# Feed-forward and rotation low parts moved between engines, loads on one queue, branch turned round, in an attention and feed-forward kernel

**Profile.** How to read it: one execution, slowest core, us unless ns; L and a number is a source line. 1 busy time by engine, 2 the same in 40 slices (tenths; PEclk the granted TensorE clock), 3 DMA queues, 4 the chain that set the end, 5 groups by cost and what they waited for, 6 DMA issues and landing times.

```text
span 527.3 us, 10589 instructions
## 1 busy us (share of the span) xinstructions
PE 485.6 (92%) x3393; PEld 316.1 (60%) x3393; DVE 421.7 (80%) x1396; ACT 328.0 (62%) x625; POOL 317.3 (60%) x400
## 2 busy tenths in 40 slices
PE   0826899999999998999999999999999999999996
PEld 0725565556565764576666755666556676576654
DVE  4463998799978997578797898979797997697954
ACT  2485248865747538925865658565866458837691
POOL 4074787698624698577936885279932695505350
PEclk9966999999999999999999999999999999999999
DMA  8269405655725235934373433921663256512001
GB/s 312 91 240 228 92 36 207 163 167 145 191 62 128 60 128 174 197 79 162 101 188 85 130 132 131 223 61 48 213 164 79 61 218 183 122 41 83 2 2 40
DMA packets 38710, 68.14 MB, mean 129 GB/s; under 512 B 4224, under 2 KB 8960, under 8 KB 38656
## 3 DMA queue, kind: packets, MB, share of 16 engines
q1 hardware_dynamic: 37680, 64.05, 43.7%
q10 hardware_dynamic: 976, 3.41, 1.6%
HBM read 37.82 MB, written 29.36 MB: 127 GB/s over the span
## 4 chain that ended last, share of the span: by engine, by line
PE 70%; DVE 14%; POOL 7%; issue 4%; DMA 2%; ACT 2%; SPq 0%; DVEq 0%; POOLq 0%; ACTq 0%
PE ps_w L478 35%; PE ps_w L488 16%; PE ps_w L561 12%; DVE ps_w L789 7%; PE ps_w L570 3%; POOL xn L365 2%; DMA cst<-shape_constants 2%; PE ps_w L499 2%; DVE row_max L789 1%; PE ps_w L576 1%; DVE h_lo L355 1%; POOL probs L868 1%; POOL rope_t L399 1%; POOL rot L392 1%; PE ps_w L540 1%
## 5 line engine op out<-in xcount | busy, mean ns | idle before, releaser
L789 DVE CUSTOM_DVE_ANT_0 ps_w<-ps_w,cst 128x384 f32<-128x384 f32 (+3 forms) x512 | 234.6, 523 | 28.9 <-PE ps_w L488 28.5
L699 ACT ACTIVATE probs<-ps_w 128x512 f32<-128x512 f32 x320 | 170.7, 622 | 24.7 <-PE ps_w L488 23.9
L868 POOL TENSOR_SCALAR_AFFINE_SELECT probs<-probs 128x256 f32<-128x256 f32 (+1 forms) x224 | 98.1, 456 | 114.3 <-ACT probs L699 114.1
L478 PE MATMUL ps_w<-xt_hi,wgu_hi 128*128 128x512 f32 x192 | 84.3, 439 | 6.3 <-issue 4.6
L561 PE MATMUL ps_w<-probs,vals 128*32 128x512 f32 (+3 forms) x1024 | 85.2, 440 | 1.0 <-POOL probs L868 0.9
L478 PE MATMUL ps_w<-xt_lo,wgu_hi 128*128 128x512 f32 x192 | 76.9, 400 | 0.0
L789 DVE DVE_READ_ACCUMULATOR2_ANT row_max<- 128x1 f32 x512 | 72.4, 141 | 0.0
L488 PE MATMUL ps_w<-q_st,k_st 49*128 49x384 f32 (+3 forms) x512 | 66.8, 351 | 0.4
L488 PE MATMUL ps_w<-k_st,q_st 48*128 48x384 f32 (+3 forms) x512 | 65.7, 347 | 1.0 <-DVE hid L821 0.8
L488 PEld LDWEIGHTS ps_w<-q_st,k_st 49*128 49x128 f32 x512 | 39.9, 185 | 36.4 <-issue 18.4
L488 PEld LDWEIGHTS ps_w<-k_st,q_st 48*128 48x128 f32 x512 | 39.8, 185 | 35.3 <-issue 17.7
(11 more groups left out here) (94 smaller groups left out, 829.6 us busy)
## 6 DMA issues: line engine op xcount, KB each, us to landing
q_st<-parts_q SPq DMA_DIRECT2D x64, 192.0 KB, 3.9
k_st<-parts_k SPq DMA_DIRECT2D x64, 192.0 KB, 4.8
parts_q<-high_low SPq DMA_DIRECT2D x16, 512.0 KB, 2.8
parts_k<-high_low SPq DMA_DIRECT2D x14, 512.0 KB, 2.8
xn<-x SPq DMA_DIRECT2D x8, 512.0 KB, 4.5
parts_q<-high_low SPq DMA_DIRECT2D x16, 256.0 KB, 3.1
res<-x_t SPq DMA_DIRECT2D x8, 512.0 KB, 4.7
result<-res SPq DMA_DIRECT2D x8, 512.0 KB, 2.8
```

Source lines behind the costliest of these rows:

```text
L478: last = pe.matmul(dst, w, m, start=(i == 0), stop=(i == len(terms) - 1))
L699: nc.scalar.activation(probs[:, 2 * c + a, :], w_of(kind, b, i // 2, a)[:, :], ACT.Exp, scale=QSCALE).then_inc(exp_done, 1)
L789: last = nc.vector.tensor_tensor_reduce(out=ps[:, col:col + w], in0=ps[:, col:col + w], in1=cst[:, C_MASK + SEQ - w:C_MASK + SEQ], scale=1 ...
L868: nc.gpsimd.affine_select(out=v, in_=v, compare_op=ALU.is_ge, fill=0.0, base=0, pattern=[[0, n], [1, P]], channel_multiplier=-1).then_inc( ...
```

**Starting point.**

| | before |
|---|---|
| median of three runs | 530.95 us |
| profiled execution | 529.19 us |
| its span | 527.3 us |
| TensorE matmul busy | 485.6 us, 92% |
| VectorE busy | 421.7 us, 80% |
| ScalarE busy | 328.0 us, 62% |
| GpSimd busy | 317.3 us, 60% |
| longest wait | GpSimd for ScalarE's exponentials, 114.1 us |
| chain that ended last | TensorE 70%, VectorE 14%, GpSimd 7%, issue 4% |

**Task.**

```python
def attention(x):                       # B, S, 256
    q, k, v = x @ wq + bq, x @ wk + bk, x @ wv + bv      # 16 heads of 16
    q, k = apply_rope(q), apply_rope(k)                  # pairs (even, odd) turned by cos, sin
    scores = einsum("bhqd,bhkd->bhqk", q, k) / sqrt(16) + causal
    out = softmax(scores) @ v
    return out @ wo + bo

def ffn(x):                             # hidden 768
    h = silu(x @ w_gate.T / 127) * (x @ w_up.T / 127)
    return h @ w_down.T / 127

xn = layernorm(x)
result = x + attention(xn) * silu(ffn(xn))
```

**Modification.** The initial loads all go through SyncE's queue, in a new order with the identity last, and the constants and the weights have semaphores by piece. The two sides of TensorE's branch change places, so that the side that runs directly follows it, and the branch stands ahead of the next batch's transposes. In the first batch VectorE reads q and k from PSUM, adding the bias and multiplying in one instruction, with no eviction by ScalarE. From the second batch on, the low parts of q and k are made by GpSimd instead of VectorE. In the feed-forward, hidden tiles 1, 3 and 5 are written back into the `U` bank and split from there; tiles 0, 2 and 4 stay in SBUF. The order lists of all engines are new throughout.

```diff
+ROPE_LOWS_ON = "pool"
...
     "sp": """
-        XL0.0 BI0.0 CL0.0 ID0.0 XL0.1 WS0.0 WS1.0 WS2.0 WS3.0 RL0.0 XL0.2 RD0.0 RD1.0 RD2.0 RD3.0 MD0.0 WS0.1 MD1.0 WS1.1 WS2.1
...
+        CL0.0 BI0.0 WL0.0 XL0.0 FL0.0 FL1.0 FL2.0 CL1.0 WL1.0 ID0.0 XL0.1 WS0.0 WS1.0 WS2.0 WS3.0 RL0.0 XL0.2 RD0.0 RD1.0 RD2.0
...
     "pe": """
-        XT0.0@0 XT1.0@1 QK0.0@2 QK1.0@3 QK2.0@4 QK3.0@5 V0.0@6 V1.0@7 XT0.1@0 MX0.0@1 XT1.1@2 FLAG0.0 G0.0@3 G1.0@4 U0.0@5 G2.0@1
-        U1.0@0 U2.0@2 G3.0@3 U3.0@6 U4.0@4 U5.0@7 G4.0@5 A0.0@01 A1.0@23 QK0.1@6 A2.0@01 QK1.1@6 A3.0@23 A4.0@05 QK2.1@6 A5.0@12
...
+        XT0.0@0 XT1.0@1 QK0.0@2 QK1.0@3 QK2.0@4 QK3.0@5 V0.0@6 V1.0@7 MX0.0@0 FLAG0.0 U0.0@1 U1.0@2 G0.0@6 G1.0@3 XT0.1@7 XT1.1@0
+        G2.0@4 G3.0@5 U2.0@6 G4.0@3 U3.0@1 QK0.1@7 G5.0@0 QK1.1@2 U4.0@4 U5.0@5 QK2.1@7 QK3.1@6 A0.0@12 A1.0@03 V0.1@4 A2.0@12
...
     "act": """
-        WL0.0 WL1.0 FL0.0 FL1.0 FL2.0 WV0.0 WQ0.0 WQ1.0 WO0.0 XT0.0 XT1.0 QK0.0 QK1.0 QK2.0 HI0.0 QK3.0 WH0.0 HI1.0 SQ0.0 WH1.0
-        WH2.0 SQ1.0 HI2.0 HI3.0 SQ2.0 WC0.0 XT0.1 XT1.1 WC1.0 WC2.0 G0.0 G1.0 V0.0 V1.0 HL0.0 HL1.0 G2.0 G3.0 HL2.0 HL3.0 QK0.1 G4.0
...
+        WQ0.0 WQ1.0 WH0.0 WC0.0 WH1.0 XT0.0 WC1.0 WH2.0 XT1.0 WC2.0 WV0.0 SQ0.0 SQ1.0 SQ2.0 WO0.0 HI0.0 V0.0 V1.0 HI1.0 HI2.0 G0.0
+        G1.0 XT0.1 XT1.1 HI3.0 HL0.0 HL1.0 G2.0 G3.0 QK0.1 HL2.0 HL3.0 QK1.1 G4.0 G5.0 HI0.1 HL4.0 HL5.0 V0.1 QK2.1 QK3.1 V1.1 HI1.1
...
     "dve": """
-        MS0.0 ST0.0 NM0.0 NM1.0 NM2.0 NM3.0 WV0.0 WQ0.0 WQ1.0 XT0.0 XT1.0 RP0.0 RP1.0 RP2.0 RP3.0 RP4.0 LO0.0 RP5.0 RP6.0 RP7.0
-        ST0.1 LO1.0 RP8.0 RP9.0 RP10.0 RP11.0 LO2.0 LO3.0 SQ0.0 MX0.0 XT0.1 XT1.1 G0.0 G1.0 U0.0 U1.0 ST0.2 HL1.0 G2.0 G3.0 U2.0
...
+        MS0.0 WQ0.0 WQ1.0 ST0.0 NM0.0 NM1.0 NM2.0 NM3.0 XT0.0 XT1.0 WV0.0 RP0.0 RP1.0 ST0.1 RP2.0 SQ0.0 RP3.0 LO0.0 RP4.0 RP5.0
+        MX0.0 RP6.0 RP7.0 LO1.0 RP8.0 RP9.0 RP10.0 LO2.0 RP11.0 G0.0 G1.0 LO3.0 U0.0 U1.0 XT0.1 XT1.1 HL1.0 G2.0 G3.0 U2.0 U3.0
...
     "pool": """
-        MS0.0 ONE0.0 RS0.0 WO0.0 RS0.1 NM0.1 NM1.1 NM2.1 NM3.1 WL0.0 WL1.0 HL0.0 WL2.0 HL2.0 RS0.2 RP0.1 NM0.2 RP1.1 NM1.2 RP2.1
-        RP3.1 RP4.1 HL4.0 RP5.1 NM2.2 NM3.2 RP6.1 RP7.1 RP8.1 RP9.1 B0.0 RP10.1 RP11.1 B1.0 B2.0 B3.0 B4.0 B5.0 B6.0 B7.0 B8.0 B9.0
...
+        MS0.0 ONE0.0 RS0.0 WL0.0 WL1.0 WL2.0 RS0.1 WO0.0 NM0.1 NM1.1 NM2.1 NM3.1 HL0.0 RP0.1 HL2.0 RP1.1 RP2.1 RP3.1 RP4.1 HL4.0
+        RP5.1 LO0.1 RS0.2 RP6.1 RP7.1 LO1.1 RP8.1 RP9.1 RP10.1 NM0.2 RP11.1 NM1.2 NM2.2 NM3.2 LO2.1 B0.0 HL0.1 B1.0 LO3.1 B2.0 B3.0
...
+    @staticmethod
+    def reader(kind, b):
+        return "dve" if kind == "QK" and b == 0 else WORK[kind][0]
+
...
-            first = WORK[kind][0]
+            first = self.reader(kind, b)
...
-                seen[at] = (kind, kinds[kind])
+
+                if kind == "U":
+                    mine = [n for n in range(HT) if (n in POOL_LOWS) == (i in POOL_LOWS)]
+                    seen[at] = ("U", b * HT + i + 1) if i in POOL_LOWS else ("HL", b * len(mine) + mine.index(i) + 1)
+                    continue
+                seen[at] = ("RP", 6 * (i // 2) + 4 + i % 2) if kind == "QK" and b == 0 else (kind, kinds[kind] - (4 if kind == "QK" else 0))
...
+        def h_at(b, i):
+
+            return hid[:, i % HID_BUFS, :] if i in POOL_LOWS else w_of("U", b, i)[:, :]
 
         def low_part(name, eng, tensor_tensor, b, i):
             if (name == "pool") == (i in POOL_LOWS):
                 need(eng, h_hi_ready, b * HT + i + 1)
-                tensor_tensor(h_lo[:, i, :], hid[:, i % HID_BUFS, :], h_hi[:, i, :].bitcast(F32), ALU.subtract).then_inc(h_lo_ready[name], 1)
+                tensor_tensor(h_lo[:, i, :], h_at(b, i), h_hi[:, i, :].bitcast(F32), ALU.subtract).then_inc(h_lo_ready[name], 1)
 
...
-        def raw_at(n):
-            return start_raw if n == 0 else qk_raw
...
-        def rotate(eng, tensor_tensor, b, i, other):
+        def rotate_start(dve, b, i):
+
+            t, step = divmod(i, 6)
+            e, part = divmod(step, 3)
+            turned = rot_at(t)[:, e, :]
+            trig = [cst[:, C_COS:C_COS + SEQ], cst[:, C_SIN:C_SIN + SEQ]]
+            if part < 2:
+                if e == 0:
+                    wait_full(dve, "QK", 0, 2 * t + part)
+                if part == 1 and i > 1:
+                    need(dve, *rope_at(t if e else t - 1, 3 if e else 6))
+                nc.vector.scalar_tensor_tensor(out=rope_t[:] if part else turned, in0=w_of("QK", 0, 2 * t + part)[:, :],
+                                               scalar=bias[:, B_QK + 2 * t + part:B_QK + 2 * t + part + 1],
+                                               in1=trig[(part + e) % 2], op0=ALU.add, op1=ALU.mult).then_inc(start_rope_done, 1)
+            else:
+                need(dve, *rope_at(t, step))
+                nc.vector.tensor_tensor(turned, turned, rope_t[:], ALU.add if e else ALU.subtract).then_inc(start_rope_done, 1)
+
+        def rotate(pool, b, i):
 
             t, step = divmod(i, 6)
             e, part = divmod(step, 3)
             n = 2 * b + t
-            even, odd = raw_at(n)[:, 0, :], raw_at(n)[:, 1, :]
-            turned = rot_at(n)[:, e, :]
+            even, odd = qk_raw[:, 0, :], qk_raw[:, 1, :]
+            turned = rot[:, e, :]
             cos, sin = cst[:, C_COS:C_COS + SEQ], cst[:, C_SIN:C_SIN + SEQ]
-            done = rope_at(n, step + 1)[0]
             if part == 0:
-                need(eng, raw_ready, 2 * n + 1 + e)
-                if n > 1:
-                    need(eng, lo_ready, 2 * (n - 1) + e + 1)
-                tensor_tensor(turned, even, sin if e else cos, ALU.mult).then_inc(done, 1)
+                need(pool, raw_ready, 2 * (n - 2) + 1 + e)
+                need(pool, *lo_at(n - 1, e))
+                nc.gpsimd.tensor_tensor(turned, even, sin if e else cos, ALU.mult).then_inc(rope_done, 1)
             elif part == 1:
-                need(eng, raw_ready, 2 * n + 2)
-                if e:
-                    need(eng, *rope_at(n, 3))
-                elif n:
-                    need(eng, *rope_at(n - 1, 6))
-                tensor_tensor(other, odd, cos if e else sin, ALU.mult).then_inc(done, 1)
+                need(pool, raw_ready, 2 * (n - 2) + 2)
+                need(pool, *rope_at(n if e else n - 1, 3 if e else 6))
+                nc.gpsimd.tensor_tensor(rope_t[:], odd, cos if e else sin, ALU.mult).then_inc(rope_done, 1)
             else:
-                need(eng, *rope_at(n, step))
-                tensor_tensor(turned, turned, other, ALU.add if e else ALU.subtract).then_inc(done, 1)
+                need(pool, *rope_at(n, step))
+                nc.gpsimd.tensor_tensor(turned, turned, rope_t[:], ALU.add if e else ALU.subtract).then_inc(rope_done, 1)
+
+        def lo_at(n, e):
+
+            if n < 2 or ROPE_LOWS_ON == "dve":
+                return lo_ready["dve"], 2 * n + e + 1
+            return lo_ready["pool"], 2 * (n - 2) + e + 1
+
+        def rope_low(name, eng, tensor_tensor, b, i):
+            t, e = divmod(i, 2)
+            n = 2 * b + t
+            need(eng, hi_ready, 4 * b + i + 1)
+            tensor_tensor(part_at(n, e, 1), rot_at(n)[:, e, :], part_at(n, e, 0).bitcast(F32), ALU.subtract).then_inc(lo_ready[name], 1)
...
                 elif kind == "CL":
-                    sp.dma_start(cst[:, C_MASK:], consts[:, C_MASK:]).then_inc(const_in, 16)
+                    if i == 0:
+                        sp.dma_start(cst[:, C_COS:], consts[:, C_COS:]).then_inc(trig_in, 16)
+                    else:
+                        sp.dma_start(cst[:, C_MASK:C_COS], consts[:, C_MASK:C_COS]).then_inc(mask_in, 16)
+                elif kind == "WL":
+                    if i == 0:
+                        sp.dma_start(attn_w[:, :, 0:2 * DM], w_attn[:, :, 0:2 * DM]).then_inc(wqk_in, 16)
+                    else:
+                        sp.dma_start(attn_w[:, :, 2 * DM:], w_attn[:, :, 2 * DM:]).then_inc(wvo_in, 16)
+                elif kind == "FL":
+                    sp.dma_start(ffn_w[:, i, :].bitcast(I32), w_ffn[:, i * KT * HID:(i + 1) * KT * HID]).then_inc(ffn_w_in[i], 16)
                 elif kind == "RL":
...
-                    need(sp, lo_ready, 4 * b + i + 1)
+                    need(sp, *lo_at(n, e))
...
             has_lo = pe.value_load(flag_i[0:1, 0:1], min_val=0, max_val=1)
-            with pe.If(has_lo > 0):
+            with pe.If(has_lo < 1):
+                for kind, b, i in steps[at + 1:]:
+                    do(kind, b, i)
+            with pe.Else():
                 for kind, b, i in steps[at + 1:]:
                     do(kind, b, i, low=True)
-            with pe.Else():
-                for kind, b, i in steps[at + 1:]:
-                    do(kind, b, i)
...
-                if kind == "WL":
-                    act.dma_start(attn_w[:, :, 0:2 * DM] if i == 0 else attn_w[:, :, 2 * DM:],
-                                  w_attn[:, :, 0:2 * DM] if i == 0 else w_attn[:, :, 2 * DM:]).then_inc(attn_w_in, 16)
-                elif kind == "FL":
```

(45 more changed lines are left out.)

265 lines of the change are left out of this document (133 added, 132 removed).

**Outcome.** The edit saved 2.5% of the run time.

The changed kernel takes 516.72 us (median of four runs, 515.56 to 518.25) against 530.35 us beside it: a ratio of 0.975, 95% interval 0.9713 to 0.9786, or 13.6 us less. The profiled execution has a span of 515.3 us, 12.0 us less than before.

The account below looks back on a forecast made before the run. TensorE was taken to bound the kernel from 60 us on, with the gain before that: 10 us net of 30 us idle. 531 less 10 is 521 us, range 511 to 529.

Parts of the forecast that it names:

- the whole gain, 10 us: First 60 us: of 30 us in which TensorE is idle, 10 us net were expected back.
- the feed-forward would start much earlier: Start: first feed-forward matmul near 31 us instead of 43.78 us, with an earlier branch and its taken path near.
- The identity, last of ten loads: Start: first transpose slips from 13.40 to about 15 us; with the second eviction, about 3 us lost towards q and k.
- the second high part, behind casts on ScalarE: Start: second eviction waits behind casts; with the late identity, about 3 us lost on the way to q and k.
- The flag, forecast near 28 us: Start, TensorE's branch: flag near 28 us, as casts and square sums come earlier on ScalarE; q, k, v end near 30.
- The first scores, forecast for 46 us at the earliest: First batch: VectorE needs until about 35 us for the rotation, so first scores can't run much before 46 us.
- later little changes: After 60 us: TensorE bounds the kernel, busy 57.95 of 60 us, so little changes there.
- the low parts' 22 us off VectorE and 37 us onto GpSimd: After the start: 28 of 30 low parts of q and k move, 0.80 us each on VectorE, about 1.32 on GpSimd.
- The way to the slower side that the forecast named: GpSimd's low parts delay masks and next q and k: 2 us in each of seven batches, 535 us; slower 0.08.
- Longer held banks and freed buffers: Feed-forward: less waiting for hidden buffers and longer holding of PSUM banks roughly cancel.

**Why the prediction was right, and for half of the gain only by its size.**

The forecast was 521 us with a range of 511 to 529 us; 516.7 us lies inside. It took TensorE for the limit after 60 us, and looked for the whole gain, 10 us, before that. The start brought only about 6 us, and about 6 us came from where nothing was expected. That the total still came out near is luck: one term was too large and another was missing, and the two errors nearly cancel.

**The main cause.** The largest single piece is that VectorE is relieved of the low parts of q and k, in order lists that are made for it. With these 28 instructions back on VectorE and nothing else changed, the kernel took 534.8 us: 18.0 us more, which is over the whole gain of 13.6 us. The near side of the branch is worth 5.0 us and splitting three hidden tiles from PSUM 7 us or more, while the lists, loads and first rotation without these three took 553.8 us, 23 us more than the kernel before. The gain is what is left of pieces that need each other.

**The start: right in kind, sized too high.** It foresaw that the feed-forward would start much earlier, as the branch waits for less and its taken side is near. It starts 6.0 us earlier (37.78 us instead of 43.78), not the 13 us forecast. Two delays were sized too small. The identity, last of ten loads, was to cost 1.6 us and cost 5.3 us (18.67 us instead of 13.40); with the identity first alone the kernel took 513.3 us. And the second high part, behind casts on ScalarE, cost 2.4 us more (3.78 us of waiting instead of 1.40), so that the first q matmul was 7.6 us later than before, where 3 us were forecast. The flag, forecast near 28 us, came at 36.4 us although the squares had ended at 30.3 us, because the product over them stands behind q, k and v in TensorE's list and these ended at 34.6 us, not near 30. The first scores, forecast for 46 us at the earliest, start at 58.5 us, 2 us later than before; the lead lies in what TensorE does ahead of them, four q and k products of the next batch among it. The sum also left out the clock, which the forecast had read: TensorE's stretch at the lower clock shrank from 17.1 to 3.4 us, by estimate about 1.7 us of the lead.

**The branch: right, and worth more than its gap.** With only the sides swapped back the gap before the feed-forward grew from 3.05 to 6.05 us and the kernel took 521.7 us, 5.0 us more. The same swap on the kernel before brought 2.8 us by the medians side by side and 3.4 us by the ratio (0.9936).

**One queue.** The forecast saw only its harm, through the identity. With the weights on a second queue and the order kept the kernel took 521.2 us, 4.5 us more. x then shares the engines with the weights and its statistics start at 15.16 us instead of 10.89 us; but the larger part, about 3.1 us, is that the normalisation then falls beside a GpSimd subtraction and takes 4.47 us instead of 1.38 us. That meeting comes from where the two stand in these lists; with other lists two queues could cost less, which was not run.

**After 60 us: the step that failed.** The forecast said that "later little changes", because TensorE bounds that stretch, 57.95 busy of 60 us. But about 6 us were won there, and more was at stake. In the changed kernel 28 spare VectorE instructions that nothing waits for added 30.0 us to VectorE and 24.7 us to the kernel; a cheaper kind added 21.0 us and 15.9 us; the low parts of q and k put back on VectorE added 23.9 us and 18.0 us. A microsecond more on VectorE costs 0.75 to 0.82 us of the kernel's, though VectorE is busy only 78% of the span and TensorE 93%. TensorE's list mixes scores, which VectorE must empty from PSUM, with feed-forward and projections, and TensorE goes through it in order. With the low parts back on VectorE TensorE is idle for 15.4 us from 60 to 505 us instead of 3.5 us, and 10.3 us of it are waits for VectorE's row maxima, of 1.1 us at most: a sum of short waits and not a long one.

In the changed kernel VectorE works 19.1 us less than before. At the same price this would be about 14 us, by estimate, and only about 6 us were won there. It fits that the new lists without the move are slower in that stretch than the old ones (TensorE idle for 15.4 us against 6.8), so that part of what the move wins pays for the lists. The price was measured by adding work; that it holds as well for work taken away from the kernel before is not shown.

**The move and the lists belong together.** The forecast put the low parts' 22 us off VectorE and 37 us onto GpSimd at nothing. In the lists of before this move alone made the kernel 14.7 us slower (544.8 us), and in the new lists undoing it made it 18.0 us slower (534.8 us). The new lists with the low parts still on VectorE are 4 us slower than the kernel before. The way to the slower side that the forecast named, GpSimd's delay of masks and of the next batch's q and k, with 535 us, is what the move does without lists made for it: there TensorE waits 5.2 us for masks instead of 0.9, and GpSimd's share of the chain that ended last rises from 7% to 28%.

**Masks and hidden tiles.** Longer held banks and freed buffers were to cancel. With the hidden low parts back in SBUF the runs lay 7 to 16 us above the changed kernel, so they do not. ScalarE then waits 10.5 us for hidden buffers and VectorE works 4.8 us more on these low parts; but twelve list entries were moved for it, and how much of the loss is theirs stays open.

**What to carry to other kernels.**

The busy share doesn't say what an engine's time is worth when another engine's ordered list depends on it at many points: put some spare work on it and read the slope, which tells what more work costs and only suggests what less would bring. A move of work between engines has to be judged with the order of the lists made for it; judged in the old order it looked 15 us worse here, and in the new one it was worth 18 us. At the start, order the transfers and the casts by what the first matmul needs, look for the engine that fills up when something else comes earlier, and give it its independent work while it still waits: that took this kernel from 516.7 to 510.3 us.

**What the runs showed of the hardware.**

A branch of TensorE over the whole of its other side costs 3.0 us more than one whose taken side follows directly (6.05 against 3.05 us of "issue", same lists).

VectorE and GpSimd are in each other's way in SBUF. A VectorE subtraction of two SBUF tiles of 128x512 takes 0.69 us alone, and beside GpSimd's 3.49 us subtraction one took 3.75 us:

```profile
25.27 3.49 POOL L915 TENSOR_TENSOR wd_lo<-probs,wd_hi 128x1536 fp32r<-128x1536 f32 x1
...
25.56 3.75 DVE L784 TENSOR_TENSOR w_lo<-gate,w_hi 128x512 fp32r<-128x512 f32 x1 [1.20 <-ACT w_hi L684]
```

The same subtraction with one operand in PSUM was never stretched: its 24 instances in the changed kernel took 675 to 692 ns, while those of the kernel before, from SBUF, went up to 2530 ns. The Trainium skill, page "SBUF — State Buffer", section "SBUF: two separate sides", says that VectorE and GpSimd share one pair of ports under an exclusive lock, held for the whole instruction, which VectorE takes with two SBUF inputs, against a GpSimd instruction that reads SBUF, or in a two-port mode. The trace agrees: GpSimd's instruction ends at 28.76 us and VectorE's 0.55 us later, so 3.75 us is about the GpSimd instruction's rest plus VectorE's own time. With the weights on two queues the normalisation ended 1.1 us after the GpSimd subtraction beside it (18.41 to 21.83 us). And the multiplication that reads one SBUF tile, 395 ns at its shortest, was also stretched, up to 1566 ns; which mode it ran in no row here shows.

TensorE's granted clock was at 0.50, the lower of its two levels (1.2 GHz), from 31.4 to 48.5 us before the change, where it had been idle from 27.4 to 37.0 us, and after it only from 38.0 to 41.4 us, behind a gap of 3.05 us. In the lower stretch the matmuls of 512 columns follow each other every 0.43 us instead of 0.23 us. At the first q matmuls, 24.4 to 27.5 us in the changed kernel, they too follow each other every 0.43 us, although the granted clock stands at 1.00 in the profile.
